# Two attention layers take their 20-row tile first, with its scores dealt to four column groups

## The diff under test

In layers 1 and 2 the order becomes: 20-row tile, then the 21 full tiles. The keys of the short tile are dealt to four column groups of 32 partitions: groups 0 to 2 take 640 keys each, group 3 takes 788. Its matrix row is loaded in that layout, its scores are made in two chunks, its maximum is joined over the groups by a transpose, a reduction and a small matmul, and row sum and nonzero count are folded together with the output. The short tile's output is folded after the first score chunk of tile 2. Full tiles come last, so the last tile of a layer, turned by TensorE, is a full one. The query of the short tile waits for all tiles of x. For tile 1 alone, the second eight of the sixteen moves are issued by ScalarE. The index shifts that follow from the new order, the fourth copy of the tail in layer 0 and the splits of the short tile into halves are left out below.

```diff
+SHORT_KEYS = TILES // 4
+SHORT_STEP = SHORT_KEYS * P
+SHORT_END = N - 3 * SHORT_STEP
+SHORT_TAIL = SHORT_END - TAIL
+SHORT_PAD = SHORT_TAIL + P
+SHORT_GROUPS = 2
+SHORT_SETS = [(0, [k for k in range(4 * SHORT_KEYS) if k % SHORT_KEYS < 4]),
+              (1, [k for k in range(4 * SHORT_KEYS) if k % SHORT_KEYS >= 4] + [TILES - 2, TILES - 1])]
...
-    if l < 3:
+    if l == 0:
         return n
     return TILES - 1 if isinstance(n, int) and n == 0 else n - 1
+
+
+def is_short(l, n):
+
+    return isinstance(n, int) and tile_at(l, n) == TILES - 1
...
+                elif is_short(l, t):
+                    for c, p0 in enumerate(ROW_COPIES):
+                        w = SHORT_END if c == GROUPS - 1 else SHORT_STEP
+                        sp.dma_start(arow[p0:p0 + TAIL, s, 0:w], adj[MAIN:N, SHORT_STEP * c:SHORT_STEP * c + w]).then_inc(a_in[s], 16)
+                else:
+                    row0 = tile_at(l, t) * P if isinstance(t, int) else sp.snap(tile_at(l, t) * P)
+                    sp.dma_start(arow[:, s, 0:N], adj[bass.ds(row0, P), :]).then_inc(a_in[s], 16)
...
-                for h in range(2):
+                for h in range(1 if isinstance(t, int) and t == 1 else 2):
...
+                        pe.wait_ge(x_lo_done, (l + 1) * TILES)
...
+                def short_scores(l=l):
+
+                    pe.wait_ge(q_lo, (l - 1) * TILES + 1)
+                    for c in range(SHORT_GROUPS):
+                        at_least(pe, scores_taken, chunks_before(l, 0) + c - SCORE_BANKS + 1)
+                        pe.wait_ge(v_lo, l * TILES + last_in_bank(c) + 1)
+                        n = 0
+                        for qh, xh in ((0, 0), (0, 1), (1, 0)):
+                            for k in range(KD):
+                                for i in range(GROUPS):
+                                    first = SHORT_STEP * i + 512 * c
+                                    w = min(512, (SHORT_END if i == GROUPS - 1 else SHORT_STEP) - 512 * c)
+                                    last = nc.tensor.matmul(score_bank[c][i * SQ:(i + 1) * SQ, 0:w], qT[:, 0, qh, k, 0:SQ],
+                                                            xT[:, xh, k, first:first + w], start=(n == 0), stop=(n == 3 * KD - 1))
+                                n += 1
+                        last.then_inc(scores_ready, 1)
+
+                def turn_top(l=l):
+
+                    pe.wait_ge(short_top_set, l)
+                    nc.tensor.transpose(bank[4][0:1, 0:P], short_top[:, :], ident[:, :]).then_inc(short_turned, 1)
+
+                def spread_top(l=l):
+
+                    pe.wait_ge(short_picked, l)
+                    nc.tensor.matmul(bank[4][:, P:P + 1], top_spread[0:1, :], ones[0:1, 0:1], start=True, stop=True)\
+                        .then_inc(short_spread, 1)
+
+                def turn_short(g, l=l):
+
+                    pe.wait_ge(tail_copied, ends_before(l, 0) + 1)
+                    pe.wait_ge(scores_taken, chunks_before(l, 1) + g + 3)
+                    for n, j in enumerate(range(4 * g, SHORT_PAD // P if g else 4)):
+                        last = nc.tensor.transpose(turn_bank[g][:, n * P:(n + 1) * P], arow[:, 0, j * P:(j + 1) * P], ident[:, :])
+                    last.then_inc(group_turned, 1)
+
+                def aggregate_short(l=l):
+
+                    at_least(pe, out_taken, l * TILES - 1)
+                    pe.wait_ge(v_lo, (l + 1) * TILES)
+                    nth = 0
+                    for g, keys in SHORT_SETS:
+                        pe.wait_ge(group_lo, nth_group(l, 0, g) + 1)
+                        for k in keys:
+                            for ph, vh in ((0, 0), (0, 1), (1, 0)) if k < TILES - 1 else ((0, 0),):
+                                c = nth % GROUPS
+                                last = nc.tensor.matmul(out_bank[0][c * SQ:(c + 1) * SQ, :], pT[:, 0, ph * TILES + k, 0:SQ],
+                                                        v16[:, k, vh, :], start=(nth < GROUPS), stop=(nth >= 3 * TILES - 2 - GROUPS))
+                                nth += 1
+                    last.then_inc(used, 1)
...
+                    if is_attention[l]:
+                        pe.wait_ge(exps_done, (l - 1) * TILES + 1)
+                        nc.tensor.matmul(bank[4][:, 2 * P:2 * P + 2], fold[:, :], parts[:, :], start=True, stop=True)
...
+                    short = is_attention[l] and is_short(l, t)
                     if is_attention[l] and not is_tail(t):
                         for c in range(CHUNKS):
+                            if short and c == 1:
+                                turn_top()
+                            if short and c == 2:
+                                spread_top()
+                            if short and c == CHUNKS - 1:
+                                turn_short(0)
                             scores(t + 1, 1 - s, c)
                             if c == 2 and not (isinstance(t, int) and t >= LAST):
                                 query(t + 2)
+                            if isinstance(t, int) and t == 1 and c == 0:
+                                fold_parts(l, 0)
+                    if short:
+                        turn_short(1)
+                        aggregate_short()
+                        return
                     aggregate(t, s)
...
-                    for c in range(CHUNKS):
-                        scores(0, 0, c)
-                        if c == 2:
-                            query(1)
+                    short_scores()
+                    query(1)
...
+                def move_second_half(l=l):
+
+                    act.wait_ge(flipped, inner(l, 1) + 1)
+                    at_least(act, half_lo[1], inner(l, 1))
+                    for i in (2, 3):
+                        for g in range(GROUPS):
+                            act.dma_start(columns[g * SQ:(g + 1) * SQ, i, :, :],
+                                          blocks[i * SQ:(i + 1) * SQ, g, :, :]).then_inc(moved[1], 16)
...
+                    if is_short(l, t):
+                        for rows_, w in SHORT_ROWS:
+                            last = nc.scalar.activation(arow[rows_, 0, 0:w], arow[rows_, 0, 0:w], ACT.Exp, bias=negmax[rows_, 0:1],
+                                                        scale=const[rows_, 0:1], accum_out=parts[rows_, 0:1])
+                        last.then_inc(exps_done, 1)
+                        return
...
+                def short_logits(l=l):
+
+                    n = chunks_before(l, 0)
+                    dve.wait_ge(a_in[0], a_loaded(l, 0, 0))
+                    if l == 1:
+                        dve.wait_ge(counted, 1)
+                    nc.vector.memset(arow[3 * SQ:P, 0, SHORT_END:SHORT_PAD], 0.0)
+                    for c in range(SHORT_GROUPS):
+                        dve.wait_ge(scores_ready, n + c + 1)
+                        for rows_, w in SHORT_ROWS if c else ((slice(0, P), 512),):
+                            end = w if c else 512
+                            a = arow[rows_, 0, 512 * c:end]
+                            b = score_bank[c][rows_, 0:end - 512 * c]
+                            if l == 1:
+                                last = nc.vector.tensor_tensor(a, b, a, ALU.mult)
+                            else:
+                                last = nc.vector.scalar_tensor_tensor(a, a, const[rows_, 1:2], b, ALU.mult, ALU.add)
+                        last.then_inc(scores_taken, 1)
+                    dve.wait_ge(scores_taken, n + SHORT_GROUPS)
+                    nc.vector.tensor_reduce(cmax[:, 0, 0:1], arow[:, 0, 0:512], AX.X, ALU.max)
+                    for rows_, w in SHORT_ROWS:
+                        last = nc.vector.tensor_reduce(cmax[rows_, 0, 1:2], arow[rows_, 0, 512:w], AX.X, ALU.max)
+                    last.then_inc(short_step, 1)
+                    dve.wait_ge(short_step, SHORT_STEPS * (l - 1) + 1)
+                    nc.vector.tensor_reduce(short_top[:, :], cmax[:, 0, 0:2], AX.X, ALU.max).then_inc(short_top_set, 1)
...
+                def short_largest(l=l):
+
+                    dve.wait_ge(short_turned, l)
+                    nc.vector.tensor_reduce(top_row[0:1, :], bank[4][0:1, 0:P].rearrange("p (c r) -> p r c", c=GROUPS), AX.X, ALU.max)\
+                        .then_inc(short_step, 1)
+                    dve.wait_ge(short_step, SHORT_STEPS * (l - 1) + 2)
+                    nc.vector.tensor_copy(top_spread[0:1, :].rearrange("p (c r) -> p c r", c=GROUPS),
+                                          top_row[0:1, None, :].broadcast_to([1, GROUPS, SQ])).then_inc(short_picked, 1)
...
+                            if c == CHUNKS - 1 and first:
+                                lo_of_short(0)
                             take_scores(t + 1, 1 - s, c)
+                            if c == 0 and first:
+                                short_largest()
                             if c == 2 and not last:
                                 query_low(t + 2, s)
```

(86 more changed lines are left out.)

132 lines of the change are left out of this document (78 added, 54 removed).

## The program it belongs to

```python
x = _layernorm(x + _L0_gnn_ref(x, adj, L0_gnn_W, L0_gnn_b))          # (D^-1/2 adj D^-1/2 x) W.T + b
x = _layernorm(x + _L1_gnn_ref(x, adj, L1_gnn_W_Q, L1_gnn_W_K, L1_gnn_W_V))
x = _layernorm(x + _L2_gnn_ref(x, adj, adj, L2_gnn_Wq, ...))
x = _layernorm(x + _L3_gnn_ref(x, adj, deg[..., None], L3_gnn_W, L3_gnn_b))  # relu(pooled W + b)

# layer 1:
scores = jnp.einsum('nd,md->nm', H @ W_Q, H @ W_K) * A * scale
attn = jax.nn.softmax(scores, axis=1);  return attn @ (H @ W_V)
# layer 2:
a = q @ k.T * scale + spatial_encoding + edge_encoding      # both are adj
attn = jax.nn.softmax(a, axis=-1);      return attn @ v
```

## The kernel as it stood

| what | before |
| --- | --- |
| median of three runs | 2313.64 us |
| profiled execution, its own time | 2309.98 us |
| its span | 2308.4 us |
| TensorE matmuls busy | 2261.5 us (98%), 12815 of them |
| VectorE busy | 1420.3 us (62%) |
| ScalarE busy | 560.5 us (24%) |
| score matmuls (L826) | 617.4 us, 3168 of them |
| exponentials of a tile (L1074) | 2643 ns each, 44 of them |
| granted TensorE clock, mean | 0.993 |
| DMA, mean over the span | 150 GB/s |

### Profiler output for the unedited kernel

One profiled execution on the slowest core, in us unless ns is written; L12 is line 12 of the kernel. 1 busy time (PEld: TensorE's weight loads), 2 busy tenths in 40 slices (PEclk: granted clock), 3 DMA queues, 4 the chain that ended last, 5 costly groups with the idle time before them and its releaser, 6 DMA issues.

```text
span 2308.4 us, 33774 instructions
## 1 busy us (share of the span) xinstructions
PE 2261.5 (98%) x12815; PEld 1153.7 (50%) x12815; DVE 1420.3 (62%) x2670; ACT 560.5 (24%) x743; POOL 162.0 (7%) x291
## 2 busy tenths in 40 slices
PE   6989999999999999999999999999999999999998
PEld 4545555555555555555554555555455554444443
DVE  5796666654677666767676566666666667433332
ACT  3883333222211222121233221221222223200000
POOL 0001111110000000000000000000000000011110
PEclk8999999999999999999999999999999999999999
DMA  9647877860344444344453044443444445233432
GB/s 367 251 189 270 308 274 267 293 221 1 101 126 122 121 125 117 108 118 119 120 174 107 25 140 120 123 116 108 117 118 118 121 113 158 93 135 139 153 143 77
DMA packets 121517, 347.16 MB, mean 150 GB/s; under 512 B 22078, under 2 KB 55870, under 8 KB 103266
## 3 DMA queue, kind: packets, MB, share of 16 engines
q1 hardware_dynamic: 107170, 298.29, 40.3%
q0 software_dynamic: 14256, 47.62, 6.2%
HBM read 209.67 MB, written 78.49 MB: 125 GB/s over the span
## 4 chain that ended last, share of the span: by engine, by line
PE 85%; DVE 5%; SPq 3%; issue 3%; ACT 3%; DMA 2%; POOL 0%; DVEq 0%; ACTq 0%; POOLq 0%
PE bank L911 45%; PE bank L826 22%; PE bank L797 8%; PE bank L811 5%; PE bank L847 2%; SPq L523 2%; PE bank L863 1%; ACT junk L971 1%; DMA arow<-in_adj 1%; DVE cmax L1413 1%; PE bank L738 1%; DVE deg L1204 1%; ACT arow L1074 1%; DVE pT L1353 1%; PE bank L908 0%
## 5 line engine op out<-in xcount | busy, mean ns | idle before, releaser
L911 PE MATMUL bank<-v,pT 128*128 128x512 f16 x5248 | 1159.7, 379 | 2.3 <-DVE pT L1357 1.8
L911 PEld LDWEIGHTS bank<-v,pT 128*128 128x128 f16 x5248 | 511.5, 98 | 587.1 <-issue 4.9
L826 PE MATMUL bank<-xT,qT 128*128 128x512 f16 (+1 forms) x3168 | 617.4, 354 | 0.5 <-DVE qT L1390 0.5
L826 PEld LDWEIGHTS bank<-xT,qT 128*128 128x128 f16 x3168 | 293.2, 98 | 312.3 <-DVE qT L1390 1.0
L1034 ACT ACTIVATE pT<-columns 128x1408 f16<-128x1408 f32 x80 | 110.2, 1377 | 564.5 <-DMA columns<-blocks 564.5
L797 PE MATMUL bank<-w,xT 128*128 128x512 f16 x1056 | 231.8, 379 | 2.0 <-ACT v L1017 1.2
L1074 ACT ACTIVATE arow<-arow,negmax,const 128x2708 f32<-128x2708 f32 x44 | 116.3, 2643 | 372.0 <-DVE negmax L1431 196.8
L1288 DVE STREAM_TRANSPOSE blocks<-arow 128x2688 f32<-128x2688 f32 x40 | 119.1, 2979 | 120.2 <-ACT arow L1074 120.2
L797 PEld LDWEIGHTS bank<-w,xT 128*128 128x128 f16 x1056 | 102.2, 98 | 128.0 <-issue 8.2
L1413 DVE TENSOR_REDUCE cmax<-arow 128x1 f32<-128x512 f32 (+1 forms) x264 | 158.9, 615 | 2.5
L1366 DVE SCALAR_TENSOR_TENSOR pT<-bank,ascale,pT 128x512 f16<-128x512 f32 x132 | 88.0, 679 | 94.6 <-ACT pT L1056 94.0
(11 more groups left out here) (188 smaller groups left out, 1326.8 us busy)
## 6 DMA issues: line engine op xcount, KB each, us to landing
arow<-in_adj SPq DMA_DIRECT2D x67, 1354.0 KB, 6.5
columns<-blocks SPq DMA_DIRECT2D x640, 88.0 KB, 2.1
turned_adjacency<-pT SPq DMA_DIRECT2D x22, 1376.0 KB, 6.3
pT<-turned_adjacency SPq DMA_DIRECT2D x22, 1376.0 KB, 5.8
x_rows<-xn POOLq DMA_DIRECT2D x66, 256.0 KB, 2.4
x_turned<-xt SPq DMA_DIRECT2D x264, 64.0 KB, 4.5
xr<-x_rows POOLq DMA_DIRECT2D x66, 256.0 KB, 3.1
blocks<-x_turned SPq DMA_DIRECT2D x46, 256.0 KB, 5.2
```

The costliest lines, as they stand in the source:

```text
L826: last = nc.tensor.matmul(b[:, 0:w], qT[:, s, qh, k, :], xT[:, xh, k, 512 * c:512 * c + w], start=(n == 0), stop=(n == 3 * KD - 1))
L911: last = nc.tensor.matmul(out_bank[s][:, :], pT[:, s, ph * TILES + k, :], v16[:, k, vh, :], start=(k == 0 and ph + vh == 0), stop=(k == TI ...
```

## Measured

Run time stayed within half a per cent, down by 0.21%.

Over 8 runs each, the kernel takes 2305.43 us (2302.6 to 2309.59) against 2310.57 us before. The ratio is 0.9979, with a 95% interval of 0.9970 to 0.9988: about 5 us less. The profiled execution after has a span of 2302.5 us against 2308.4, so 5.9 us less. The forecast was 13 us.

What follows compares the result with a forecast made beforehand. TensorE, busy 98% of the span, was taken to bound the kernel: 2313.6 us less about 25 us of work and waits leaving, plus about 12 us of new waits, gave 2300.6; predicted 2300.5 us, range 2292 to 2308.

Steps and rivals of the forecast that it cites:

- the 20-row tile's scores: Layers 1 and 2: dealing the short tile's scores to four column groups cuts 14.2 us to 5.9, saving 8.3 us a layer.
- the fold of the short tile's output into one result: After tile 2's first score chunk: TensorE waits for VectorE's copy, about 5 us in layer 1 and 2 in layer 2.
- the dealt scores: Short tile's scores in four column groups: 96 matmuls at the short aggregation's 61 ns each, 5.9 us a layer at most.
- The forecast's case against the change: Column groups don't overlap for the short scores: 16 us a layer, waits stay, 2318 us; slower was given 0.03.
- the transposes and the waits that go: Short tile: 15 fewer transposes, 2.3 us a layer; waits in its aggregation (1.7 us) and around tile 0's transposes (about 2).
- The wait for the query's low half: Before tile 1's scores: TensorE waits for ScalarE and VectorE, 1.5 us in layer 1, about 3 us in layer 2.
- The halved moves: Tile 1's moves, halved by two issuers, should land before its aggregation, some 24 us after its scores.

## Review

### Why the prediction was wrong: direction right, size missed

The kernel became 5 us faster (ratio 0.9979), and 13 us was forecast. It became faster because the 20-row tile's scores, dealt to four column groups, take about 9.6 us less TensorE time in each of the two attention layers. It fell short of the forecast because the fold of the short tile's output into one result, with its wait and with what stands behind the wait, cost 12.7 us, where 7 us were set down for it.

**The main cause of the gain.** TensorE is the limit at the start of both attention layers, and the 20-row tile's scores there fell from 13.7 to 4.1 us a layer, from start to start. That is what pays: with these matmuls made three times over, 8.0 us more a layer, the kernel took 2321.3 us and was 15 us slower than the changed one. The forecast was right in kind and had both sizes too high. For the full tile it added up 14.2 us from busy time over count (221 ns for a matmul of 512 columns), where 36 such matmuls in a row took 7.77 us, 216 ns each. For the dealt scores it took 61 ns for each of the 96 matmuls, 5.9 us, and they took 43 ns on average; 48 of them are of 128 or 276 columns. The Trainium skill (TensorE: Matmul & The Clock Gate, Part 3: Packing small matmuls — row/col tiling) says that small matmuls placed in different column groups run concurrently. This trace agrees: the short tile's 64 aggregation matmuls took 3.6 us, so four of them about 0.23 us, nearly as little as one of full width. The forecast's case against the change put the scores at 16 us a layer if the groups did not overlap. The 96 matmuls stream the same 32,496 columns as the 72 before, so by the forecast's own prices that case was about 14.2 us.

**The swap of tile kinds.** A full aggregation moved from the layer's start to its end, and the short one to the start, for 15 fewer transposes a layer. In layer 1 the stretch between tile 1's scores and tile 2's shrank from 17.4 to 4.8 us, with four transposes (0.4 us) moved among tile 1's scores, while the last tile's grew from 5.4 to 14.5 us: 3.1 us net. In layer 2 it was 4.2 us net. The forecast had 4.2 us a layer for the transposes and the waits that go. The small matmuls that join the short tile's maximum over the groups, 0.5 us a layer, were not in it.

**The wait for the query's low half.** Forecast 1.5 us in layer 1 and 3 us in layer 2; measured 1.42 and 3.12 us. Right.

**The fold: the wait was right, its price was not.** This is the step that failed. The sum had waits of 5 and 2 us before the fold, and they measured 4.81 and 2.30. But from the start of tile 2's scores to tile 1's aggregation TensorE took 16.4 us before, and 24.9 (layer 1) and 20.6 us (layer 2) after: 8.5 and 4.2 us more. The forecast left out two things. The fold itself now stands in this stretch (1.2 us at full clock; 0.9 and 0.8 us of it are given back at the projections of the next layer, where the fold stood before). And in layer 1 TensorE came out of the 4.8 us idle at half clock: granted 0.50 until about 4.7 us after it started again, so that the fold's matmuls took 2.3 instead of 1.2 us and two score chunks 6.4 instead of 5.2 us. Placing the fold one chunk later made layer 1 5.0 us shorter, with the wait at 2.2 us and no fall of the clock; moving VectorE's 2.9 us count out of the way made it 3.5 us shorter, with the wait at 1.95 us. The Trainium skill (TensorE: Matmul & The Clock Gate, Part 1: The HAM clock gate) says that the throttled clock is the default and that activity releases it. This trace agrees: the clock was 0.50 when the matmuls came back after the idle stretch, and with matmuls running it was 1.00 again from about 605.4 us.

**Layer 0 was not in the sum at all.** The change also gives the 20-row tail a fourth copy in layer 0. Layer 1's first projection came at 501.9 instead of 499.2 us. With four copies put into the old kernel alone, the last degree sum, which waits for that load, started 2.0 us later and the kernel took 2314.2 us (ratio 1.0021). With three copies put back in the new kernel (together with the later fold in layer 1, 2301.6 us in all), layer 0's aggregation started 2.2 us earlier (152.15 instead of 154.35 us), but the first projection still came at 502.0 us, as a wait at 222.6 us was 2.6 us long instead of 0.5. So the copy has a cost, and how much of the 2.7 us is its own stays open.

**The halved moves.** The forecast said only that they would land in time. They did: tile 1's aggregation waited 0.4 us in layer 2 and not at all in layer 1. With SP issuing all sixteen, layer 1 took the same 717.4 us, yet the kernel took 2308.0 us (ratio 0.9995, 0.9985 to 1.0004). Whether that difference belongs to the moves is not settled.

The whole sum, read from start to start in the two profiled executions, both attention layers together:

| term | forecast, us | measured, us |
| --- | --- | --- |
| short tile's scores | -16.6 | -19.2 |
| transposes and waits that go, with the swap | -8.3 | -7.3 |
| small matmuls that join the maximum | none | +1.1 |
| query of tile 1, with its wait | +4.5 | +4.9 |
| tile 2's scores with the fold | +7 | +12.7 |
| fold no longer at the next layer's projections | none | -1.7 |
| layer 0 | none | +2.7 |
| the rest, mostly waits before later aggregations in layer 2 | none | +0.9 |
| sum | -13.4 (rounded to 13) | -5.9 |

The fold alone, less what is given back, is 4.0 us of the miss of 7.5, and layer 0 is 2.7. The other terms missed by 3.4 us, and the scores, which gave 2.6 us more than forecast, hide most of that. Executions with equal code differ in layer 2 by up to 3 us, and in the fold's stretch there by 1.5 us, so the last digits of these rows are of one execution only.

### What to carry to other kernels

In this kernel, where TensorE is busy 98% of the time, work added at its limit counted about in full (8.0 us a layer added, 7.3 and 9.4 us measured), so work removed there pays. But every new wait must be priced with what stands behind it: the work placed there and the stretch at half clock after it. A matmul that waits for another engine's copy belongs behind as much of TensorE's other work as the copy takes to come, which pays only until the next limit is met: one chunk later paid 5.0 us in layer 1 and nothing in layer 2, where the turned tile was the next limit and a wait of 2.9 us came before its aggregation. Edits to the preparation that look like bookkeeping, such as one more copy of a load that the first reduction waits for, belong in the sum.

### What the runs showed of the hardware

The clock after an idle stretch of TensorE is not settled by the stretch alone. After the 4.8 us wait of layer 1 it was 0.50. After waits of 2.3 us before layer 2's fold it stayed at 1.00 in the changed kernel and fell to 0.57 in the one with all moves by SP. The window behind that fold, in the changed kernel:

```profile
1317.00:1320.00 3.00, 2.88 (x12) 1.40 (x13) 1.46 (x5) 0.00 (x0) 0.00 (x0) 1.00 0.78 219
```

The same for the kernel with all moves by SP:

```profile
1319.00:1323.00 4.00, 4.00 (x12) 1.51 (x11) 3.48 (x8) 0.00 (x0) 0.56 (x1) 0.57 0.63 148
```

The next two chunks took 5.34 us in the first and 7.03 in the second. With VectorE's count moved out of the way, a wait of only 1.95 us was followed by a clock of 0.71 and chunks of 6.90 us; with the fold one chunk later, a wait of 2.22 us was followed by 1.00. A wait of 2 to 3 us can so cost up to 1.7 us more, or nothing.

The first eight moves of tile 1 were used 9.4 us after the first issue when ScalarE's queue moved eight more at the same time (597.05 to 606.48), and 7.7 us after it with SP alone (597.87 to 605.61; 6.7 us in the kernel before, 605.40 to 612.05). The last eight were used at most 10.8 us after the first issue with two queues, and 12.6 us after it with SP alone (610.44). So with two queues the last moves came earlier here, and the first eight later.
